# A mixed kernel of scan, expert and ternary layers: five of the expert layer's down products as three rounded products, and another order of GpSimd's sums

### What is the reference?

```python
def moe(x):                       # 64 experts of 96 hidden channels
    logits = x @ gate_weight.T
    combine = renormalised_top8(softmax(logits))
    for wgu, wd, we in experts:
        gate, up = split(x @ wgu)
        act = silu(gate) * up
        acc += we[:, None] * (act @ wd)      # the down product
    return acc

x = x + tanh(g_xattn[0]) * scan_layer(ctx, layernorm(x), L0)
x = x + tanh(g_ffn[0])   * moe(layernorm(x))
x = x + tanh(g_xattn[1]) * scan_layer(ctx, layernorm(x), L1)
x = x + tanh(g_ffn[1])   * ternary_ffn(layernorm(x))
```

### What does the change do?

Steps 15, 17, 19, 20 and 21 (FINE) form the down product from rounded parts, as gate and up are formed: ScalarE writes a rounded copy of the step's down weights (`down_round`) and of its `act` (`act_round`), GpSimd writes the rests (`down_rest`, `act_rest`), and TensorE adds three fp32r products for each tile: rounded by rounded, rounded by rest, rest by rounded. The new buffers have three slots (NF). `yacc` takes the newest finished pair of states instead of the one before it, and now stands first in GpSimd's order of a step. For space, the second du buffer goes, `row1` moves into combT, and three tiles of the last layer move into whi, wlo and taps1.

```diff
 SUMS = {2: 0, 4: 1, 14: 2}
+FINE = (15, 17, 19, 20, 21)
+NF = 3
 SUMED = {4: 0, 9: 1, 15: 2}
 STATE = {5 + k + k // 4: k for k in range(DS)}
 LOAD_BC = {13: 4, 15: 5, 18: 6, 20: 7}
-YACC = {s + NSP: k // 2 - 1 for s, k in STATE.items() if k % 2 and k > 1 and s + NSP < STEPS}
+YACC = {s + NSP: k // 2 for s, k in STATE.items() if k % 2}
...
         nrnd = sb("nrnd", [P, 1])
-        row1 = sb("row1", [P, L])
...
         delta = [sb(f"delta{ly}", [P, NH, L])[:] for ly in range(2)]
-        du = [sb(f"du{ly}", [P, NH, L])[:] for ly in range(2)]
+        du = [sb("du0", [P, NH, L])[:]]
         CS = sb("CS", [3 * BC, L], BF16)
...
         combT = sb("combT", [P, L], F32R)
+        row1 = combT[:].bitcast(F32)
         eye2 = sb("eye2", [P, E], F32R)
...
         xsp = sb("xsp", [P, KD, 2, L], F32R)
+        dhi = sb("dhi", [P, NF, DWW], F32R)
+        dlo = sb("dlo", [P, NF, DWW], F32R)
+        ahi = sb("ahi", [P, NF, TW], F32R)
+        alo = sb("alo", [P, NF, TW], F32R)
         act = work[:, 0:NACT]
...
-        hadr = sb("hadr", [P, KD, D], F32R)[:]
-        bThi, bTlo = [sb(f"bT{i}", [P, HID], F32R)[:] for i in range(2)]
-        hident = sb("hident", [P, NT, P])
+        hadr = whi[:, 1, 0:KD * D].rearrange("p (k f) -> p k f", k=KD)
+        bThi, bTlo = whi[:, 0], wlo[:, 0]
+        hident = taps1[:, 0].rearrange("p (j t) -> p j t", j=NT)
         x2, x3 = us[0][:, 0], us[0][:, 1]
...
             pool.memset(nrnd[:], -ROUND)
-            pool.memset(row1[:], 1.0)
+            pool.memset(row1, 1.0)
             pool.memset(y1[:, 1], 0.0)
...
             pool.wait_ge(sm("comb_ready"), 1)
-            for s in range(EARLY, STEPS):
-                rest_of(s)
+            def down_rest(s):
+
+                i = FINE.index(s)
+                pool.wait_ge(sm("dhi_done"), i + 1)
+                if i >= NF:
+                    pool.wait_ge(sm("down_ready"), FINE[i - NF] + 1)
+                pool.tensor_tensor(dlo[:, i % NF], rawd[:, s % NDW], dhi[:, i % NF].bitcast(F32), ALU.subtract).then_inc(sm("dlo_done"), 1)
+
+            def act_rest(s):
+
+                i = FINE.index(s)
+                pool.wait_ge(sm("ahi_done"), i + 1)
+                if i >= NF:
+                    pool.wait_ge(sm("down_ready"), FINE[i - NF] + 1)
+                pool.tensor_tensor(alo[:, i % NF], act[:, s % NACT], ahi[:, i % NF].bitcast(F32), ALU.subtract).then_inc(sm("alo_done"), 1)
+
+            for s in range(EARLY, STEPS + 5):
                 if s in YACC:
                     yacc(YACC[s])
-            for m in range(len(YACC), NPAIR):
-                yacc(m)
+                if s - 5 in FINE:
+                    act_rest(s - 5)
+                if s < STEPS:
+                    rest_of(s)
+                if s - 4 in FINE:
+                    down_rest(s - 4)
...
             pick_experts(1)
+            def act_round(s):
+
+                i = FINE.index(s)
+                act_e.wait_ge(sm("wmul_done"), s + 1)
+                if i >= NF:
+                    act_e.wait_ge(sm("down_ready"), FINE[i - NF] + 1)
+                A(ahi[:, i % NF], act[:, s % NACT], ACT.Copy).then_inc(sm("ahi_done"), 1)
+
+            def down_round(s):
+
+                i = FINE.index(s)
+                act_e.wait_ge(sm(f"ld_dw{s % NDW}"), 16 * (s // NDW + 1))
+                if i >= NF:
+                    act_e.wait_ge(sm("down_ready"), FINE[i - NF] + 1)
+                A(dhi[:, i % NF], rawd[:, s % NDW], ACT.Copy).then_inc(sm("dhi_done"), 1)
+
             for s in range(STEPS):
                 c, j = divmod(s, CSTEPS)
                 tanh_gate(s)
+                if s - 1 in FINE:
+                    act_round(s - 1)
                 if s == 1:
...
                     exp_dA(1, STATE[s + 1])
+                if s in FINE:
+                    down_round(s)
                 if j == 2 and c + 2 < NCH:
...
-                pe.wait_ge(sm(f"ld_dw{s % NDW}"), 16 * (s // NDW + 1))
-                pe.wait_ge(sm("wmul_done"), s + 1)
-                w3 = rawd[:, s % NDW].rearrange("p (b d) -> p b d", b=SB)
+                if s in FINE:
+                    i = FINE.index(s)
+                    pe.wait_ge(sm("dlo_done"), i + 1)
+                    pe.wait_ge(sm("alo_done"), i + 1)
+                    dh, dl = [w[:, i % NF].rearrange("p (b d) -> p b d", b=SB) for w in (dhi, dlo)]
+                    parts = ((ahi[:, i % NF], dh), (ahi[:, i % NF], dl), (alo[:, i % NF], dh))
+                else:
+
+                    pe.wait_ge(sm(f"ld_dw{s % NDW}"), 16 * (s // NDW + 1))
+                    pe.wait_ge(sm("wmul_done"), s + 1)
+                    parts = ((act[:, s % NACT], rawd[:, s % NDW].rearrange("p (b d) -> p b d", b=SB)),)
                 for b in range(SB):
                     for j in range(NT):
                         t = slice(b * L + j * P, b * L + (j + 1) * P)
-                        ins = pe.matmul(PS[:, DOWN, j * D:(j + 1) * D], act[:, s % NACT, t], w3[:, b],
-                                        start=(s == 0 and b == 0 and j == 0),
-                                        stop=(s == STEPS - 1 and b == SB - 1), skip_group_check=True)
+                        for a, w3 in parts:
+                            ins = pe.matmul(PS[:, DOWN, j * D:(j + 1) * D], a[:, t], w3[:, b],
+                                            start=(s == 0 and b == 0 and j == 0),
+                                            stop=(s == STEPS - 1 and b == SB - 1), skip_group_check=True)
                 ins.then_inc(sm("down_ready"), 1)
```

### Where does the old version spend its time?

How to read it: one execution, slowest core, us unless ns; L and a number is a source line. 1 busy time by engine, 2 the same in 40 slices (tenths; PEclk the granted TensorE clock), 3 DMA queues, 4 the chain that set the end, 5 groups by cost and what they waited for, 6 DMA issues and landing times.

```text
span 185.7 us, 3304 instructions; the slowest of 8 cores (184.5 to 185.7 us)
## 1 busy us (share of the span) xinstructions
PE 175.4 (94%) x1149; PEld 154.8 (83%) x1149; DVE 144.3 (78%) x256; ACT 125.5 (68%) x248; POOL 100.4 (54%) x94
## 2 busy tenths in 40 slices
PE   4999898969999999999999999999999999999994
PEld 4976666638899999999999999999999999876682
DVE  0589999998574569999489894898948989466993
ACT  2779799889964966888748886935868622432432
POOL 2039789899329975555845858558588020411100
PEclk9999999999999999999999999999999999999999
DMA  6899994041895775149789999998221100000000
GB/s 126 219 314 327 335 328 174 2 113 19 116 319 179 188 247 184 56 51 309 135 200 310 276 244 198 70 304 339 68 56 56 56 4 0 2 0 0 4 0 28
DMA packets 10896, 27.66 MB, mean 149 GB/s; under 512 B 1496, under 2 KB 2680, under 8 KB 10496
## 3 DMA queue, kind: packets, MB, share of 16 engines
q1 hardware_dynamic: 10592, 26.35, 52.4%
q10 hardware_dynamic: 288, 1.10, 2.0%
HBM read 27.29 MB, written 0.16 MB: 148 GB/s over the span
## 4 chain that ended last, share of the span: by engine, by line
PE 79%; DVE 7%; ACT 4%; issue 3%; POOL 2%; DMA 2%; DVEq 0%
PE banks L826 24%; PE banks L837 22%; PE banks L824 12%; PE banks L665 4%; DVE hs L1049 3%; DMA pa<-in_pa 2%; PE banks L715 2%; PE banks L661 2%; PE banks L809 2%; DVE prod L1061 1%; POOL dBu L348 1%; ACT banks L479 1%; PE banks L669 1%; PE banks L765 1%; PE banks L905 1%
## 5 line engine op out<-in xcount | busy, mean ns | idle before, releaser
L365 POOL TENSOR_TENSOR wlo<-rawgu,whi 128x512 fp32r<-128x512 f32 x48 | 61.3, 1300 | 30.1 <-ACT whi L468 30.1
L826 PE MATMUL banks<-xsp,whi 128*128 128x256 f32 x368 | 67.0, 282 | 0.0
L826 PEld LDWEIGHTS banks<-xsp,whi 128*128 128x128 f32 x368 | 57.2, 191 | 0.5
L824 PE MATMUL banks<-xsp,wlo 128*128 128x256 f32 x184 | 55.8, 303 | 0.0
L837 PE MATMUL banks<-rawd,work 128*128 128x256 f32 x192 | 44.9, 379 | 0.0
L1049 DVE TENSOR_TENSOR_SCAN hs<-banks,dBu 128x512 f32<-128x512 f32 x32 | 38.8, 1216 | 1.5
L837 PEld LDWEIGHTS banks<-rawd,work 128*128 128x128 f32 x192 | 34.9, 190 | 3.9
L581 ACT ACTIVATE work<-banks 128x512 f32<-128x512 f32 x24 | 14.3, 596 | 32.6 <-PE banks L826 31.0
L824 PEld LDWEIGHTS banks<-xsp,wlo 128*128 128x128 f32 x184 | 35.1, 191 | 0.5
L1151 DVE SCALAR_TENSOR_TENSOR work<-work,banks 128x512 f32<-128x512 f32 x24 | 16.4, 685 | 17.0 <-ACT work L581 16.9
L479 ACT ACTIVATE banks<-delta,Aneg 128x255 f32<-128x255 f32 x64 | 27.7, 466 | 2.8 <-DVE hs L1049 2.8
(11 more groups left out here) (195 smaller groups left out, 205.8 us busy)
## 6 DMA issues: line engine op xcount, KB each, us to landing
rawgu<-in_experts SPq DMA_DIRECT2D x24, 512.0 KB, 9.4
rawd<-in_experts SPq DMA_DIRECT2D x24, 256.0 KB, 8.2
stage<-in_wffn SPq DMA_DIRECT2D x2, 1024.0 KB, 15.7
B0s<-rows_b SPq DMA_DIRECT2D x4, 256.0 KB, 5.9
stage<-in_wffn ACTq DMA_DIRECT2D x1, 1024.0 KB, 14.4
taps<-in_taps SPq DMA_DIRECT2D x1, 640.0 KB, 7.4
cz<-rows_c SPq DMA_DIRECT2D x4, 128.0 KB, 7.6
hs<-rows_b SPq DMA_DIRECT2D x2, 256.0 KB, 6.9
```

The source lines that it names most:

```text
L365: pool.tensor_tensor(wlo[:, s % NSP, z], rawgu[:, s % NGU, z], whi[:, s % NSP, z].bitcast(F32), ALU.subtract).then_inc(sm("lo_done"), 1)
L824: pe.matmul(to, l4[:, k, g, f], xsp[:, k, 0], start=(k == 0), stop=False)
L826: ins = pe.matmul(to, h4[:, k, g, f], xsp[:, k, i], start=False, stop=(i == 1 and k == KD - 1))
```

### What were the times without the change?

| | us |
|---|---|
| median of 3 executions | 187.31 (186.93 to 210.19) |
| the profiled execution: time, span of the slowest core | 187.71, 185.7 |
| TensorE busy | 175.4 (94%) |
| VectorE busy | 144.3 (78%) |
| ScalarE busy | 125.5 (68%) |
| GpSimd busy | 100.4 (54%) |
| the down product's 192 records (PE, L837) | 44.9 |

### What was expected?

The prediction took TensorE, busy without a gap through the late steps, to set the time. Five steps saving 0.29 us each give 187.31 - 1.45 = 185.9 us, with added work hidden on other engines; range 185.2 to 187.2 us.

### Did it help?

The edit saved 0.74% of the run time.

The changed kernel takes 185.91 us (median of 4, 185.75 to 186.11). The kernel before took 187.45 us beside it; the ratio is 0.9926, 95% interval [0.9907, 0.9945]. That is 1.5 us less, clear of noise and far within 2%. One disturbed execution of before, at 210.19 us, is left out of the ratio; the median of its three others is 187.31 us.

A forecast was written before the change was run, and what follows sets the result against it.

The forecast's parts named there:

- the shorter product: On TensorE in five steps: a down product takes 1.44 us instead of 1.73, saving 0.29 us each, 1.45 us together.
- The added work: Per changed step, two ScalarE copies of about 0.57 us and two GpSimd subtractions of about 1.28 us, fitting in spare room.
- The predicted delay of up to 6.4 us: On GpSimd, four subtractions and one sum before its last gate and up rest, 6.4 us, which still fits.
- How late the tanh may come: ScalarE's tanh in nearly full step 20 may come about 3 us late before TensorE runs short of freed banks.
- The order of the sums: On GpSimd, the newest pair's sum sometimes waits for VectorE, within the same slack; no time gained or lost.
- The way to a slower time: ScalarE's or GpSimd's in-order waits make TensorE wait some 3 us, ending at about 189 us; slower by over 2%: chance 0.03.

### Why was the prediction right, and how near its limit the change stands?

**The main cause, the shorter product, and its size.** The cause of the shorter time is that five of the 24 down products cost TensorE less in three rounded products than in one float32 product. The prediction said that TensorE alone sets the time in the late steps, that a float32 down product takes 1.73 us and one of twelve rounded products 1.44 us, and that five times 0.29 us comes off: 185.9 us. The measured time is 185.91 us. That the two agree to 0.01 us is luck, since executions of the changed kernel spread over 0.36 us; that they agree to a few tenths is not. The chain of waits shows the rounded down products at exactly 1.44 us, the closing run of four at 6.33 us in place of 6.91, and the stretch from the first of them to the end of the expert layer at 28.59 us in place of 30.00, 1.41 us shorter. With all down products in float32 and nothing split for them, but the new order of the sums and the moved tiles kept, the kernel took 187.45 us, a ratio of 0.9997 [0.9984, 1.0009] to the kernel before. With the splitting kept as well and only the products back in float32, it took 187.34 us, 0.9985 [0.9970, 1.0000]. So the form of the five products is the whole gain.

What the runs show of the price is this. Rounded products come at 0.24 us for two, 0.120 us each. A float32 product of the same shape takes 1.73 / 4 = 0.43 us, so three rounded ones (0.36 us) save 0.07 us for each of the four tile pairs. Why a float32 product costs so much more, no run shows. The Trainium skill (FP8 and Floating Point Precision, TensorE Precision Notes) says that a true float32 product makes four passes through the array; 0.43 us for one against 0.120 us for a rounded product fits that, at 0.108 us a pass, but the trace has two records per float32 product, so it does not show the four. The Trainium skill (TensorE: Matmul & The Clock Gate, Back-to-back issue gap) gives N / 2.4 + 2.5 ns for an isolated product at full clock; by it twelve of 256 columns would take an estimated 1.31 us. The trace has 1.44 us, and the measurement decides. Each rounded product brings its own weight load (60 loads for the 60 products); that this makes the difference is not shown.

**The added work is free.** The prediction said that ScalarE's and GpSimd's additions fit in time in which they had waited. With that work kept and its results unused, the down products in float32 again, the kernel took 187.34 us, a ratio of 0.9985 [0.9970, 1.0000] to the kernel before. GpSimd was busy 12.6 us more there (12.7 in the changed kernel), and the last rest it makes for gate and up still ended at 141.9 us (142.0), some 11 us before its user began. The predicted delay of up to 6.4 us did not come: the idle time of 0.8 to 2.7 us in each step took it all in. That bound was too large, without effect on the sum. On ScalarE the prediction had step 19 full and step 20 nearly so: its tanh waited 0.18 and 0.42 us for TensorE, so they were. How late the tanh may come before TensorE runs short, put at 3 us, no run tested.

**The order of the sums is worth nothing.** The prediction gave it no time, and with the old order put back the kernel kept the gain: 186.11 us, 0.9918 [0.9895, 0.9942].

**The way to a slower time did not open.** It was a wait of ScalarE or GpSimd, in order, for the down weights of one of the five steps or for the newest pair of scan states, that would make TensorE wait some 3 us. GpSimd did wait for the newest pair, 0.6 to 3.0 us at a time, and TensorE had no wait from it.

**What the prediction did not weigh: the far side of the path.** It counted what TensorE saves, but not how much it could save before another engine ends the expert layer. That engine is VectorE, which multiplies the last step's activations by the routing weights before their down product can start. In the changed kernel it is done at 158.94 us and TensorE comes to that product at 160.38, so 1.4 us were left. Shorter early steps bring VectorE forward as well, but only by 1.3 us, and then it works without a pause. By these two numbers TensorE could save an estimated 2.7 us more before it waits.

Two runs show the edge. With only one of the three products in all five steps, TensorE had 4.8 us less to do and the kernel gained only 0.96 us more (184.95 us). TensorE waited 2.1 us for that weighing on all eight cores. On six of them the granted clock then fell, to 0.50 on the slowest, where the last down product took 3.59 us in place of 1.97. With one product in only three of the steps and three in the last two, TensorE had 2.9 us less to do, the wait was 0.2 us, the clock stayed at 1.00 and the kernel took 183.53 us, 2.4 us less than the changed kernel. Both runs leave products out, so they show times and are no better forms of the change. The change itself stayed inside its margin, which is why its simple sum held.

### What carries over to other kernels?

Where TensorE is busy without a gap, the gain of a cheaper product can be summed from the spacing of its starts in the chain of waits (0.120 us for a rounded one against 0.43 us for float32). The records' own lengths overlap and mislead: three records of 283 ns are longer than the two of 379 ns that they replace, which would make this change a loss.

Before adding up larger gains of this kind, look at the last product of the stage and ask when its slowest input is ready. The distance between the two is what can be gained without a wait, plus what the change itself brings that input forward (here 1.4 and 1.3 us). A short wait there can cost twice, once as itself and once as a lower clock behind it.

### What did the runs show of the hardware that was not expected?

In the run with one product of the three in all five steps, TensorE had been busy without a gap from 120 to 155 us at full clock when it waited 2.1 us. The granted clock was still 1.00 during the wait. Behind it, from 158 to 160 us, it was 0.50 (the 1.2 GHz level) on core 0 and 1.00 (2.4 GHz) on core 7, though the wait was the same (2.13 and 2.12 us), and core 7's span was 180.7 us against 183.2. It fell on six of the eight cores and held on two. In the other three executions of this kernel five to seven cores have the lower mean clock (0.988 to 0.991), and not always the same ones. The slowest core gives the time, so a fall on any core can count in full. What decides on which core it falls is not shown. The Trainium skill (TensorE: Matmul & The Clock Gate, Loop structure matters more than you think) warns that long waits for DMA between products let the clock drop. Here the wait was short and for VectorE; the clock dropped on core 0, and core 7 shows that it need not.
